# Loading y in sixteen parts of 256 KB spread over eight tiles, in place of two whole images of 2 MB

## The edit

Each step of the first eight tiles of a pair now issues one 512-position part of each of the two images of the next pair (256 KB each), at the place in the step where all of both images was issued at the first tile. The wait ahead of it is on the same event, the last add of the pair whose slots are overwritten. The semaphore of an image counts eight parts in place of one load. For the first pair all sixteen parts are issued before the stage's loop.

```diff
-            def load_y(r, pair):
+            def load_y(r, pair, part):
+                at = slice(part * TOK, (part + 1) * TOK)
                 for img in range(2):
                     b = 2 * pair + img
-                    src = (y_dram[b, :, :] if isinstance(r, int)
-                           else y_dram[bass.ds(4 * r + b, 1), :, :].rearrange("a p n -> p (a n)"))
-                    sp.dma_start(y_ring[:, b % 4, :], src).then_inc(y_loaded[b % 4], 16)
+                    src = (y_dram[b, :, at] if isinstance(r, int)
+                           else y_dram[bass.ds(4 * r + b, 1), :, at].rearrange("a p n -> p (a n)"))
+                    sp.dma_start(y_ring[:, b % 4, at], src).then_inc(y_loaded[b % 4], 16)
...
-            load_y(0, 0)
+            for part in range(IMG_TILES):
+                load_y(0, 0, part)
...
-                if has(PT) and c % PT == 0 and c >= 0:
-
-                    if not isinstance(r, int) or c:
-                        wait_c(sp, x2_ready, r, c - 1)
+                if has(PT - c % PT) and c % PT < IMG_TILES and c >= 0:
+
+                    if not isinstance(r, int) or c >= PT:
+                        wait_c(sp, x2_ready, r, c // PT * PT - 1)
                         sp.sem_inc(passed, 1)
-                    load_y(r, c // PT + 1)
+                    load_y(r, c // PT + 1, c % PT)
...
-                        alone(pool, y_loaded[b % 4], 16 * (r + b // 4 + 1))
+                        alone(pool, y_loaded[b % 4], 16 * IMG_TILES * (r + b // 4 + 1))
```

## What the kernel has to compute

```python
# layer 0
x = x + hermite_conv(_ln_c(x))            # degree 8, pointwise over channels
t = _to_tokens(x)
t = t + recurrence(_ln_t(t))              # y_t = sigmoid(bn(Wx)_t + y_{t-1} @ V.T); its output is "y"
x = _from_tokens(t, x)
# layer 1
x = x + blur4x4(_ln_c(x))                 # depthwise, [1,3,3,1] x [1,3,3,1]
t = _to_tokens(x)
t = t + expert_choice_ffn(_ln_t(t))       # softmax over tokens, top 8 tokens of each of 64 experts
x = _from_tokens(t, x)
```

## Where the time went without the edit

| | |
|---|---|
| median of three runs | 5629.66 us |
| profiled execution's own time | 5633.86 us |
| span of its trace | 5632.0 us |
| PE busy | 4611.7 us (82%) |
| DVE busy | 3890.6 us (69%) |
| ACT busy | 2492.4 us (44%) |
| POOL busy | 2211.3 us (39%) |
| y loads: 32 of 2048.0 KB, median from issue to landing | 11.9 us |
| x1 loads: 256 of 256.0 KB, median | 3.0 us |
| token stores: 256 of 256.0 KB, median | 3.4 us |

### One profiled run, no edit

How to read it: one execution, slowest core, us unless ns; L and a number is a source line. 1 busy time by engine, 2 the same in 40 slices (tenths; PEclk the granted TensorE clock), 3 DMA queues, 4 the chain that set the end, 5 groups by cost and what they waited for, 6 DMA issues and landing times. The chain is left out here.

```text
span 5632.0 us, 81128 instructions
## 1 busy us (share of the span) xinstructions
PE 4611.7 (82%) x18767; PEld 2731.3 (48%) x18767; DVE 3890.6 (69%) x12815; ACT 2492.4 (44%) x5675; POOL 2211.3 (39%) x3490
## 2 busy tenths in 40 slices
PE   7999999999999999999979847776777777765577
PEld 3444444444444444444433326666666666662233
DVE  6777777777777777777767646766776676672444
ACT  3444444444444444444437635555555555550000
POOL 2333232322322232223220018777777877871000
PEclk9999999999999999999999868888888888887666
DMA  1221212121221212121229985565565555549899
GB/s 47 76 74 64 78 61 77 61 75 64 75 76 63 78 60 78 60 79 60 78 86 375 399 325 190 182 198 171 168 201 179 167 186 198 165 150 341 327 414 384
DMA packets 434568, 871.35 MB, mean 155 GB/s; under 512 B 27760, under 2 KB 161328, under 8 KB 417776
## 3 DMA queue, kind: packets, MB, share of 16 engines
q1 hardware_dynamic: 429552, 857.75, 43.4%
q0 software_dynamic: 4608, 9.45, 0.6%
HBM read 429.83 MB, written 437.26 MB: 154 GB/s over the span
## 5 line engine op out<-in xcount | busy, mean ns | idle before, releaser
L526 PE MATMUL psum<-basis,herm 128*128 128x512 f32 x4608 | 2146.7, 593 | 0.0
L526 PEld LDWEIGHTS psum<-basis,herm 128*128 128x128 f32 x4608 | 817.1, 191 | 736.1 <-issue 620.9
L692 DVE SCALAR_TENSOR_TENSOR basis<-z,basis 128x512 f32<-128x512 f32 x1792 | 1142.7, 685 | 0.0
L566 ACT ACTIVATE t_tm<-psum,shift,rstd 128x128 f32<-128x128 f32 x1024 | 384.8, 456 | 1210.3 <-DVE shift L678 1210.3
L665 DVE BATCH_NORM_STATS2 sub_stats<-psum 128x6 f32<-128x128 f32 x2048 | 454.4, 284 | 420.3 <-PE psum L512 420.3
L1046 ACT ACTIVATE tokens<-psum,shift_t,root_t 128x128 f32<-128x128 f32 x1024 | 385.4, 459 | 699.0 <-POOL shift_t L1111 570.2
L1018 PE MATMUL psum<-band,blur_in 128*128 128x320 f32 (+4 forms) x2944 | 657.2, 377 | 1.7 <-ACT blur_in L1046 1.7
L622 POOL TENSOR_TENSOR var_eps<-moments,eps_t 128x4 f32<-128x4 f32 x256 | 51.1, 200 | 1516.0 <-DVE moments L670 1516.0
L1018 PEld LDWEIGHTS psum<-band,blur_in 128*128 128x128 f32 x2944 | 538.7, 208 | 111.9 <-issue 17.1
L625 POOL TENSOR_TENSOR rstd<-var_eps,minus_half 128x4 f32<-128x4 f32 x512 | 573.8, 1121 | 45.0 <-POOL var_eps L622 9.5
L978 PE MATMUL psum<-ident,x_ring 128*128 128x128 f32 x2048 | 337.0, 304 | 230.1 <-ACT tokens L1046 101.9
(11 more groups left out here) (135 smaller groups left out, 6183.7 us busy)
## 6 DMA issues: line engine op xcount, KB each, us to landing
chunk<-wx_dram SPq DMA_DIRECT2D x40, 2048.0 KB, 19.7
x_in<-in_x_dram SPq DMA_DIRECT2D x256, 256.0 KB, 3.0
x_dram<-x SPq DMA_DIRECT2D x256, 256.0 KB, 2.1
wx_dram<-wx SPq DMA_DIRECT2D x32, 2048.0 KB, 6.6
y_dram<-chunk SPq DMA_DIRECT2D x32, 2048.0 KB, 18.7
x_ring<-x_dram SPq DMA_DIRECT2D x256, 256.0 KB, 3.0
y_ring<-y_dram SPq DMA_DIRECT2D x32, 2048.0 KB, 11.9
x_dram<-x_ring SPq DMA_DIRECT2D x256, 256.0 KB, 2.0
```

The lines of the kernel that those rows point to most:

```text
L526: mm = pe.matmul(p_conv[c % 2][:], herm[:, k, :], basis[:, c % 2, k, :], start=(k == 0), stop=(k == DEG))
L566: ins = act.activation(dst[:, at], src[:, at], func, bias=bias[:, j:j + 1], scale=scale[:, j:j + 1])
L692: dve.scalar_tensor_tensor(basis[:, k, d, :], z2[:, k, :], float(CENTRE[d]), basis[:, k, d - 2, :], ALU.subtract, ALU.mult).then_inc(basis ...
```

## Timing with the edit

Change in run time: -1.7%.

The changed kernel takes 5535.65 us (5519.33 to 5538.11, four runs) against 5628.96 us (5624.9 to 5634.2, four runs) for the kernel before, measured together: ratio 0.9828, 95% interval 0.9807 to 0.9848. It is 93 us faster, by the interval 86 to 109 us. The forecast was 5510 us.

A forecast was written before the change was run, and what follows sets the result against it. No engine is full; a chain of hand-overs stops once per pair. Of 11 us lost, 2 to 3 are given back: 15 x 8 = 120 us, 5630 - 120 = 5510 us, range 5480 to 5565.

The forecast's parts named there:

- The place of the stall: Channel stage, once per pair: all engines stop when the token store behind y is late; ACT waits 10.79 us for it.
- SyncE's hold-up: SyncE held 6.20 us issuing an x load behind y, so the next token store goes out only at 4118.72 us.
- One shared queue as the cause: Token store and x loads share the queue of the two y loads, which take 8.3 to 14.9 us to land.
- The loss per pair: Gap between x3 stores in the channel stage: 15.6 us against a normal 4.5, so 11 us lost per pair.
- Leftover waits of 2 to 3 us per pair: Short waits expected to remain in the fastest of the eight steps, given back from the 11 us per pair.
- fifteen pairs alike: The gain of 8 us per pair was counted for fifteen y loads: 15 x 8 = 120 us.
- The strongest way to the other side: Token stores behind y in eight steps each delay ACT 1.5 us: 12 us per pair, about 5645 us; slower 0.03.
- What should stay: The other gap, 4149 to 4164 us, POOL busy 12.54 of 15 us, stays; last y part has three steps' slack.

## Afterwards

### Why the forecast was right in direction and 26 us too low

The forecast was 5510 us with a range of 5480 to 5565, faster with a chance of 0.93; measured were 5535.65 us, which lies in the range.

**The main cause.** Before, 4.2 MB of y were put into the DMA engines at the first tile of each pair, at 354 GB/s a load of some 12 us. The token store (256 KB of ACT's output, from one of four buffers) issued directly behind it landed 13.7 to 15.2 us later, in the fourteen pairs in which ACT waited. ACT could have used its buffer 5.8 to 7.5 us after the issue, when the other thing that it needs for the next tile, the shift that POOL computes for the normalising, was there. The rest was lost, and the other engines stopped behind ACT. Spread over eight tiles, the same bytes leave the longest token store at 6.7 us; the one issued behind the first parts of y lands within 4.5 us, and ACT never waits for one: 128.8 us of that wait became none. The gap from the third to the fourth x3 store of a pair fell from 14.1 to 7.0 us and no other of the sixteen gaps moved by more than 0.2 us (medians over the fourteen pairs in the middle). These pairs got 7.3 us shorter each, 102.2 us together, and the first pair 4.2 us; the stage got 106.2 us shorter in the trace, and the timed median 93 us.

**The place of the stall: right.** I had looked for the one place per pair where all engines stop, and named the token store held up by y. With all sixteen parts issued at the first tile again, the kernel took 5645.37 us, slower than before; with no y loads at all from the third pair on, 5537.49 us, the same as the changed kernel. With the two whole images issued four tiles apart, the same rows and bytes, it took 5555.59 us, 79 us less than before. So it is the concentration in time, and spreading removes all of its cost that can be measured.

**Which store: SyncE's hold-up had no part in it.** I had named the token store right behind y, but then led ACT's wait over the next one, which SyncE could issue only at 4118.72 us, after being held 6.20 us in an x load. This went into no term of the sum. ACT's wait ended at 4121.52 us, which is 15.2 us after the issue at 4106.32 us of the store directly behind y. SyncE's hold-up fell in the same stretch, but is not what ACT waited for. With that store moved ahead of y, ACT waited for the next one, which took 15.8 us, and the kernel took 5578.45 us.

**One shared queue as the cause: wrong in part.** I had put the delay down to the queue that y shares with the token stores. With y issued from ACT into another queue, the same token store still took 13.3 us to land and the kernel took 5596.96 us. In 6 us of that trace SyncE's queue started 132 packets of 2 KB and y's queue 136 of 16 KB, so SyncE's queue moved 0.27 MB and y's 2.2. A queue without y did not protect the store from y's load on the DMA engines. Whether smaller rows of y in that second queue would is open. The 27 us that this gained go with y being issued earlier against the tiles, 4.1 us before the store and not 1.1; how much of them that explains was not measured apart.

**The loss per pair: mis-sized.** I had taken 15.6 - 4.5 = 11 us, with 15.6 us read from one pair, where the median pair has 14.1, and 4.5 us as the normal step, which is the gap just before it in that pair (4107.15 to 4111.64 us). The fourth tile's step also holds the selection of the top values (the logits copied by ACT, then DVE's maximum) and takes 7.0 us with y spread, and 6.9 us with no y loads at all. The true loss was 14.1 - 7.0 = 7.1 us. It is also less than the 9.2 us of ACT's mean wait, which I had called all on the path, since POOL worked on during it: without it ACT waits for POOL's shift 28.8 us more (570.2 to 599.0 us). Its waits fell by 100.0 us net and not 128.8, which is 7.1 us in each of fourteen pairs.

**Leftover waits of 2 to 3 us per pair: they did not come.** Each of the eight steps carries 0.5 MB more, but at the first tile, where the stall was, the token store behind y's parts lands in 3.2 to 4.5 us and ACT writes its buffer 5.9 us or more after the issue. In all eight steps the store had landed at least 1.5 us before ACT wrote. The two errors partly cancelled, 8 us per pair forecast and 7.1 us true, so that the forecast came so near is in part luck. I had also counted fifteen pairs alike, where the first lost 4.2 us. The remaining difference, 106 us in the trace against 93 us timed, lies within the interval of the timed gain, 86 to 109 us; where it comes from was not found.

**The strongest way to the other side** was that each of eight steps would pay 1.5 us for the y part ahead of its token store. The median token store did get slower, 4.0 us against 3.4, by 0.6 us, and none of it reached ACT.

**What should stay, stayed.** The gap of 15.9 us after the eighth tile is 15.9 us after the change too, and the last y part, issued three steps ahead of its use, was never waited for.

### What to carry to other kernels

Look in a timeline for the moment when a large prefetch is issued, and compare the landing time of the small transfers in flight with the time until their buffers' next users have all else that they need (here 15.2 us against 6.0 us in one pair); what stands above that slack is about the loss, whatever the prefetch's own deadline is. Spread the prefetch so that each step's total fits into the step. Here the whole spread gave 93 us, halving the burst 79 us and swapping two issues 45 us, while another queue gave 27 us, and that with an earlier issue. And take the normal length of a step from the same step in another place with the same work, not from its neighbours: here 7.0 us against 4.5 us, 2.5 of the 11 us that I had called lost.

### What the runs showed of the hardware that was not expected

A token store in SyncE's queue took 13.3 us to land beside 4.2 MB that ACT had issued into a queue of its own, hardly less than the 15.2 and 15.8 us that it took behind the same bytes in SyncE's queue. Within 6 us of that burst the packets of the two queues started about one for one by number (132 to 136) and not by bytes, so the queue with rows of 2 KB got 0.27 MB and the one with rows of 16 KB 2.2 MB. Sixteen issues of 256 KB in a row took SyncE 9.06 us, 0.57 us each, and everything that it had yet to issue waited for them. And 58.8 MB of transfers (871.43 to 812.63 MB) could be left out of a stage whose DMA engines were busy 64% of the time in a pair without a change of the time that can be told from the noise, once no burst was left.
